# One-step TensorE loop with one gate bank, one buffer for x + q, and input weights in halves

**Profile.** One profiled execution on the slowest core, in us unless ns is written; L12 is line 12 of the kernel. 1 busy time (PEld: TensorE's weight loads), 2 busy tenths in 40 slices (PEclk: granted clock), 3 DMA queues, 4 the chain that ended last, 5 costly groups with the idle time before them and its releaser, 6 DMA issues.

```text
span 187.9 us, 18745 instructions
## 1 busy us (share of the span) xinstructions
PE 170.2 (91%) x8061; PEld 119.6 (64%) x8061; DVE 144.3 (77%) x783; ACT 132.2 (70%) x589; POOL 130.3 (69%) x343
## 2 busy tenths in 40 slices
PE   7675899999999999999999999999999998997920
PEld 6443667677667666777766677766776765655810
DVE  1744788888888888888888888888888884515894
ACT  4443578888888777888888778878887888633620
POOL 2623466888888788878888788887776774373293
PEclk9999999999999999999999999999999999999995
DMA  5901302330003000300030011001900000000006
GB/s 139 362 23 51 127 0 96 117 112 0 0 2 113 0 0 3 112 0 0 3 112 0 2 46 67 0 3 69 261 5 2 0 2 5 2 3 0 0 0 223
DMA packets 5080, 9.69 MB, mean 52 GB/s; under 512 B 1080, under 2 KB 3136, under 8 KB 5056
## 3 DMA queue, kind: packets, MB, share of 16 engines
q1 hardware_dynamic: 4048, 8.76, 14.3%
q10 hardware_dynamic: 1008, 0.68, 1.2%
HBM read 8.36 MB, written 1.08 MB: 50 GB/s over the span
## 4 chain that ended last, share of the span: by engine, by line
PE 66%; DVE 17%; issue 6%; DMA 3%; ACT 3%; POOL 2%; SPq 1%; DVEq 0%; POOLq 0%
PE p_x L542 21%; PE p_x L534 18%; PE p_gru L560 9%; PE p_gru L554 8%; DVE p_x L962 4%; PE p_x L655 4%; DMA wih<-in_w_ih_dram 3%; DVE q L970 2%; ACT t_full L389 2%; DVE p_x L946 2%; DVE base L949 2%; PE p_gru L549 2%; PE p_x L569 1%; DVE p_x L964 1%; DVE p_x L1146 1%
## 5 line engine op out<-in xcount | busy, mean ns | idle before, releaser
L542 PEld LDWEIGHTS p_x<-t_full,coup 128*32 128x32 f32 x4096 | 46.6, 112 | 29.7 <-ACT t_full L389 28.3
L542 PE MATMUL p_x<-t_full,coup 128*32 128x32 f32 x4096 | 59.8, 198 | 2.3 <-issue 1.3
L389 ACT ACTIVATE t_full<-p_x 128x64 f32<-128x64 f32 x127 | 28.4, 224 | 28.9 <-DVE p_x L962 23.9
L534 PE MATMUL p_x<-z,onto 128*32 128x64 f32 x1024 | 42.5, 229 | 2.6 <-issue 1.3
L534 PE MATMUL p_x<-q,onto 128*32 128x64 f32 x1536 | 42.2, 219 | 0.0
L554 PE MATMUL p_gru<-wih,x 128*32 128x192 f32 x528 | 36.0, 329 | 2.6 <-issue 1.4
L560 PE MATMUL p_gru<-whh,hT 128*32 128x192 f32 x528 | 35.9, 333 | 0.3 <-DVE hT L1012 0.3
L344 ACT ACTIVATE dist<-ixb,kon 128x256 f32<-128x256 f32 x64 | 31.9, 501 | 0.1
L534 PEld LDWEIGHTS p_x<-q,onto 128*32 128x32 f32 x1536 | 31.7, 110 | 0.0
L962 DVE SCALAR_TENSOR_TENSOR p_x<-p_x,g 128x64 f32<-128x64 f32 x96 | 21.5, 224 | 9.7 <-PE p_x L542 5.3
L534 PEld LDWEIGHTS p_x<-z,onto 128*32 128x32 f32 x1024 | 24.0, 108 | 7.5 <-issue 2.7
(11 more groups left out here) (120 smaller groups left out, 294.9 us busy)
## 6 DMA issues: line engine op xcount, KB each, us to landing
ixb<-grid_scratch SPq DMA_DIRECT2D x8, 512.0 KB, 3.7
wih<-in_w_ih_dram SPq DMA_DIRECT2D x1, 768.0 KB, 5.9
whh<-in_w_hh_dram SPq DMA_DIRECT2D x1, 768.0 KB, 7.4
out_dram<-drv SPq DMA_DIRECT2D x4, 128.0 KB, 1.8
out_dram<-drv ACTq DMA_DIRECT2D x4, 128.0 KB, 2.0
xT<-in_x_dram SPq DMA_DIRECT2D x1, 448.0 KB, 4.4
coup<-in_coup_t_dram SPq DMA_DIRECT2D x1, 256.0 KB, 3.5
xT<-in_x_dram SPq DMA_DIRECT2D x1, 256.0 KB, 3.0
```

The lines of the kernel that those rows point to most:

```text
L389: nc.scalar.activation(t_full[:, :], src, ACT.Tanh).then_inc(t_ready, 1)
L534: nc.tensor.matmul(bank[s][32 * j:32 * j + 32, :], onto[:, ONTO.index((s, k)), 32 * j:32 * j + 32], source, start=first, stop=False, skip_ ...
L542: ins = nc.tensor.matmul(bank[s][32 * j:32 * j + 32, 32 * rnn:32 * rnn + 32], coup[:, rm, P * rnn + 32 * j:P * rnn + 32 * j + 32], t_full[ ...
```

**Timings so far.**

| what | before |
|---|---|
| time, median of 3 (lowest to highest) | 189.04 us (188.65 to 189.74) |
| the profiled execution: its own time, its span | 189.78 us, 187.9 us |
| busy: TensorE, its weight loads, VectorE, ScalarE, GpSimd | 91%, 64%, 77%, 70%, 69% |
| TensorE waits, 30 to 170 us | 0.6 us for `x1`, 0.3 us for `hT` |
| TensorE waits, 0 to 30 us | issue 1.4, 1.3 and 1.3 us; 1.1 us for `onto`; 1.1 us for `bmov`; 0.6 us for the load of `wih` |
| loads of `wih` and `whh`, 768 KB each, from issue to landing | 5.9 and 7.4 us |
| mean granted TensorE clock | 0.989 of full speed |

**Computes.**

```python
def derivative(q, p, drive, coupling, bias):              # FitzHugh-Nagumo network
    dq = q - q ** 3 / 3.0 - p + drive + jnp.tanh(q) @ coupling.T + bias
    dp = EPSILON * (q + ALPHA - BETA * p)
    return dq, dp
# rk4_step: four derivatives, q and p clipped to +-20; scanned over T = 32 steps

def cell(h, x):                                           # GRU, scanned over T
    gi, gh = x @ W_ih + b_ih, h @ W_hh + b_hh             # [32, 768] each
    r = sigmoid(i_r + h_r); z = sigmoid(i_z + h_z)
    n = tanh(i_n + r * h_n)
    return (1 - z) * n + z * h

# x is [32, 32, 256] (batch, time, feature), cond is [32, 256], all float32
x = x + network(cond, cond, x, coupling, bias)
x = x + gru(cond, x, W_ih, W_hh, b_ih, b_hh)
x = x + grid_sample(x, cond)                              # linear, along the features
x = x + block_attention_layernorm(x, query=cond[1], rms_weight, Wk, Wo, gamma, beta)
```

**Patch.** TensorE's loop body becomes one step, run 32 times. There is one bank for the gates; before the bias of a step starts it anew, ScalarE reads it out with a copy into `xh` (the two parts that VectorE needs) and the tanh into `rz`. The bias moves from the end of a step behind `inject(2)` of the next, and the gate products are cut into pieces of two or four matmuls at other places. x + q has one buffer, `x1`, which ScalarE copies to `x1k` for the later sum. `wih` and `whh` are each loaded as two halves, with waits on the queue between. In step 0 some set-up on VectorE, ScalarE and GpSimd is done later.

```diff
--- before.py
+++ after.py
@@ -139,7 +139,9 @@
         bres = sb("bres", [8, N])
         bprt = sb("bprt", [8, N], BF16)
         bmov = sb("bmov", [P, N], BF16)
-        x1 = sb("x1", [P, 2, W])
+        x1 = sb("x1", [P, W])
+        x1k = sb("x1k", [P, 2, W])
+        xh = sb("xh", [P, 2, 64])
         hT = sb("hT", [P, W])
         hB = sb("hB", [P, W])
         rz = sb("rz", [P, 2, 64])
@@ -202,7 +204,8 @@
         ident = kon[:, K_ID:K_ID + P]
 
         ld_coup, ld_cond, ld_kon = sem("ld_coup"), sem("ld_cond"), sem("ld_kon")
-        ld_grid, ld_ih, ld_hh, ld_bias, ld_att, ld_kb = sem("ld_grid"), sem("ld_ih"), sem("ld_hh"), sem("ld_bias"), sem("ld_att"), sem("ld_kb")
+        ld_grid, ld_hh, ld_bias, ld_att, ld_kb = sem("ld_grid"), sem("ld_hh"), sem("ld_bias"), sem("ld_att"), sem("ld_kb")
+        ld_ih = [sem(f"ld_ih{r}") for r in range(R)]
         ld_first, ld_lb, ld_x, ld_chunk, ld_rest = sem("ld_first"), sem("ld_lb"), sem("ld_x"), sem("ld_chunk"), sem("ld_rest")
         ld_ix = [sem(f"ld_ix{h}") for h in range(8)]
         zeroed, grid_step, grid_ready, grid_out = sem("zeroed"), sem("grid_step"), sem("grid_ready"), sem("grid_out")
@@ -212,11 +215,11 @@
         sq_ready, g3_ready, base_ready, coupled = sem("sq_ready"), sem("g3_ready"), sem("base_ready"), sem("coupled")
         acc_done, p_ready, p_next, p_shown, onto_ready = sem("acc_done"), sem("p_ready"), sem("p_next"), sem("p_shown"), sem("onto_ready")
         z1_ready, z2_ready, z34_ready = sem("z1_ready"), sem("z2_ready"), sem("z34_ready")
-        x1_ready, x2_ready, x2_last, zh_ready = sem("x1_ready"), sem("x2_ready"), sem("x2_last"), sem("zh_ready")
+        x1_ready, x1_kept, x2_ready, x2_last, zh_ready = sem("x1_ready"), sem("x1_kept"), sem("x2_ready"), sem("x2_last"), sem("zh_ready")
         gate_psum, rz_ready, zg_ready, zc_ready, n_ready = sem("gate_psum"), sem("rz_ready"), sem("zg_ready"), sem("zc_ready"), sem("n_ready")
         rn_ready, pre_ready, un_ready, hB_ready, hT_ready = (
             sem("rn_ready"), sem("pre_ready"), sem("un_ready"), sem("hB_ready"), sem("hT_ready"))
-        first_act, warmed = sem("first_act"), sem("warmed")
+        first_act, xh_ready = sem("first_act"), sem("xh_ready")
         middle_act = sem("middle_act")
         h0_ready, un_last, hB_last = sem("h0_ready"), sem("un_last"), sem("hB_last")
         dist_ready, hat_ready, mix_pool, mix_dve = sem("dist_ready"), sem("hat_ready"), sem("mix_pool"), sem("mix_dve")
@@ -241,6 +244,7 @@
         g1_psum = p_x[:, W:2 * W]
         acc_psum = p_x[:, 2 * W:3 * W]
         pu_psum = p_l0[:, 0:W]
+        gates = p_gru[0]
 
 
         SELF = {2: -C, 3: -2 * C, 4: -(C / 3 + LFC[4])}
@@ -273,9 +277,13 @@
             sp.dma_start(xT[:, 0:FIRST, :], x[:, 0:FIRST, :]).then_inc(ld_first, 16)
             sp.dma_start(coup[:, :, :], coup_t).then_inc(ld_coup, 16)
             sp.dma_start(bsrc[:, :], gate_b).then_inc(ld_bias, 16)
-            sp.dma_start(wih[:, :, :, :], w_ih).then_inc(ld_ih, 16)
-            sp.dma_start(whh[:, :, :, :], w_hh).then_inc(ld_hh, 16)
+            sp.dma_start(wih[:, 0, :, :], w_ih[:, 0, :, :]).then_inc(ld_ih[0], 16)
+            sp.dma_start(wih[:, 1, :, :], w_ih[:, 1, :, :]).then_inc(ld_ih[1], 16)
             sp.dma_start(bselw[:, :], kbsel).then_inc(ld_kb, 16)
+            sp.wait_ge(z1_ready, 1)
+            sp.dma_start(whh[:, 0, :, :], w_hh[:, 0, :, :]).then_inc(ld_hh, 16)
+            sp.wait_ge(ld_ih[0], 16)
+            sp.dma_start(whh[:, 1, :, :], w_hh[:, 1, :, :]).then_inc(ld_hh, 16)
             sp.dma_start(xT[:, FIRST:MIDDLE, :], x[:, FIRST:MIDDLE, :]).then_inc(ld_x, 16)
 
             sp.wait_ge(grid_ready, 1)
@@ -353,7 +361,7 @@
             def bias_part(n):
 
                 if n == 0:
-                    act.wait_ge(warmed, 1)
+                    act.wait_ge(coupled, 2)
                     act.wait_ge(ld_bias, 16)
                     nc.scalar.copy(bmov[0:8, :], bsrc[:, :]).then_inc(part_ready, 1)
                 else:
@@ -364,20 +372,25 @@
             def gate_rz(u):
 
                 act.wait_ge(gate_psum, u + 2)
-                nc.scalar.activation(rz[:, :, :].rearrange("p g f -> p (g f)"), p_gru[u_parity[0]][:, 64:192],
+                nc.scalar.copy(xh[:, :, :], gates[:, 0:N].rearrange("p (g f) -> p g f", f=64)[:, 0:4:3, :]).then_inc(xh_ready, 1)
+                nc.scalar.activation(rz[:, :, :].rearrange("p g f -> p (g f)"), gates[:, 64:192],
                                      ACT.Tanh, scale=0.5).then_inc(rz_ready, 1)
-                act.wait_ge(rz_ready, u + 1)
+                act.wait_ge(rz_ready, u + 3)
                 nc.scalar.activation(zg[:, :], rz[:, 1, :], ACT.Copy, bias=0.5, scale=0.5).then_inc(zg_ready, 1)
+
+            def gate_n(u):
                 nc.scalar.activation(zc[:, :], rz[:, 1, :], ACT.Copy, bias=-0.5, scale=0.5).then_inc(zc_ready, 1)
-
-            def gate_n(u):
                 act.wait_ge(pre_ready, u + 1)
                 nc.scalar.activation(ng[:, :], pre[:, :], ACT.Tanh).then_inc(n_ready, 1)
 
-            u_parity = [0]
-
-            def step(t, network, gates, hats):
-                u_parity[0] = t % 2
+            def keep_x(t):
+
+                act.wait_ge(x1_ready, t + 1)
+                if t > 2:
+                    act.wait_ge(x2_ready, t - 2)
+                nc.scalar.copy(x1k[:, (t - 1) % 2, :], x1[:, :]).then_inc(x1_kept, 1)
+
+            def step(t, network, unit, hats):
                 for s in range(1, 5):
                     if network:
 
@@ -400,11 +413,11 @@
                     if s == 1:
                         if network:
                             show_p(t)
-                        if gates:
+                        if unit:
                             gate_rz(t - 2)
-                    if t == 0 and s == 1:
+                    if t == 0 and s == 3:
                         bias_part(0)
-                    if t == 0 and s == 3:
+                    if t == 0 and s == 4:
                         bias_part(1)
 
                         act.wait_ge(ld_kb, 16)
@@ -426,6 +439,8 @@
                     if s == 4:
                         if hats:
                             hat_weight(t - PEEL, 1)
+                        if network and t:
+                            keep_x(t)
 
 
             for t in range(PEEL):
@@ -544,20 +559,20 @@
                                                    start=False, stop=rm == R - 1, skip_group_check=True)
                 ins.then_inc(coupled, 1)
 
-            def gate_bias(par):
-
-                nc.tensor.matmul(p_gru[par][:, 0:N], bselb[:, :], bmov[:, :], start=True, stop=False, skip_group_check=True)
-
-            def gate_x(par, r):
-
-                for j in range(J):
-                    nc.tensor.matmul(p_gru[par][32 * j:32 * j + 32, 0:192], x1[:, par, 32 * r:32 * r + 32],
+            def gate_bias():
+
+                nc.tensor.matmul(gates[:, 0:N], bselb[:, :], bmov[:, :], start=True, stop=False, skip_group_check=True)
+
+            def gate_x(r, first, last):
+
+                for j in range(first, last):
+                    nc.tensor.matmul(gates[32 * j:32 * j + 32, 0:192], x1[:, 32 * r:32 * r + 32],
                                      wih[:, r, j, :], start=False, stop=False, skip_group_check=True)
 
-            def gate_h(par, r):
-
-                for j in range(J):
-                    ins = nc.tensor.matmul(p_gru[par][32 * j:32 * j + 32, 64:256], hT[:, 32 * r:32 * r + 32],
+            def gate_h(r, first, last):
+
+                for j in range(first, last):
+                    ins = nc.tensor.matmul(gates[32 * j:32 * j + 32, 64:256], hT[:, 32 * r:32 * r + 32],
                                            whh[:, r, j, :], start=False, stop=(r == R - 1),
                                            skip_group_check=True)
                 if r == R - 1:
@@ -568,7 +583,7 @@
                 for _ in range(count):
                     nc.tensor.matmul(bank, bselb[:, :], bmov[:, :], start=True, stop=True, skip_group_check=True)
 
-            def step(t, par):
+            def step(t):
 
                 pe.wait_ge(z1_ready, t + 1)
                 inject(1, 0, z[:, 0, :], True)
@@ -576,14 +591,15 @@
                 couple(1)
                 pe.wait_ge(z2_ready, t + 1)
                 pe.wait_ge(clipped, 2 * t + 2)
-                if par:
-                    pe.wait_ge(onto_ready, 2)
+                pe.wait_ge(onto_ready, 2)
                 inject(2, 0, z[:, 1, :], True)
                 inject(2, 1, q1[:, :], False)
+                pe.wait_ge(xh_ready, t + 1)
+                pe.wait_ge(rz_ready, t + 1)
+                gate_bias()
                 pe.wait_ge(x1_ready, t + 1)
-                if par:
-                    pe.wait_ge(ld_ih, 16)
-                gate_x(par, 0)
+                pe.wait_ge(ld_ih[0], 16)
+                gate_x(0, 0, 2)
 
                 pe.wait_ge(t_ready, t * 4 + 2)
                 couple(2)
@@ -592,36 +608,39 @@
```

(100 more changed lines are left out.)

**Forecast.** The prediction took TensorE, 91% busy, as the bound. From 189.0 us it took 3.0 off for the head and added 1.6 for the loop, giving 187.6 us, range 184.9 to 190.6.

**Outcome.** About level: a run takes 0.28% more time than it did.

| | before | after |
|---|---|---|
| time, median of 20 | 188.76 us (188.55 to 189.74) | 189.33 us (188.87 to 190.14) |
| ratio to before | | 1.0028, 95% interval 1.0017 to 1.0039 |
| profiled execution: own time, span | 189.78 us, 187.9 us | 189.0 us, 187.1 us |
| busy: TensorE, its weight loads, ScalarE | 91%, 64%, 70% | 93%, 72%, 77% |

The kernel became 0.57 us slower, a small but clear loss. The two profiles alone would say 0.8 us faster. So profiles are used here to compare stretches, and the times to judge.

A forecast was written before the change was run, and what follows sets the result against it.

The forecast's parts named there:

- -3.0 for the head: Head, before the steady loop: 2.64 us less from two first-pass stalls in step 1, 0.4 us from input weights in halves.
- +1.6 for the loop: Each of 32 steps 0.05 us longer, as TensorE at the moved bias waits for ScalarE's xh copy and rz tanh.
- the 2.64 us forecast for this term: Head, step 1: two of three TensorE stalls, read as first fetches of code, vanish with the one-step body, saving 2.64 us.
- The other 0.4 us: Head: input weights in halves start the gates earlier, 0.6 us of waiting, partly eaten by later recurrent weights; 0.4 us counted.
- TensorE waits for practically nothing: Loop: a step costs about 4.49 us and TensorE, 91% busy and taken as the bound, hardly waits there.
- the count of matmuls is unchanged: Loop: the change leaves TensorE's number of matmuls the same; only 0.05 us more per step was expected, from waiting.
- The strongest other side: Loop: the single bank makes TensorE stand 0.15 us at the bias every step, 4.8 us, giving 190.8 us; slower overall 0.24.

**Why the prediction was wrong.**

The prediction was 187.6 us, faster; the kernel took 189.33 us against 188.76, slower by 0.3%.

**The main cause.** The shorter head was real, and the loop and its end gave it back. In the profiles the head gained 3.75 us, the loop lost 2.19 us and what follows the last coupling lost 0.76 us. In the times the outcome is +0.57 us. If loop and end cost there what they cost in the profiles, the head's gain was about 2.4 us (2.19 + 0.76 - 0.57), an estimate. The forecast was 1.4 us faster: -3.0 for the head, +1.6 for the loop, nothing for the end. Each part missed by about the same: 0.6, 0.6 and 0.76 us. What costs in the loop is the bias matmul at its new place: with it there the third coupling of a step starts 1.19 us behind the second instead of 1.08. That is shown for more than half of the loop's loss, 1.20 of 2.19 us.

**The head, forecast at -3.0 us: the mechanism held, its size did not.** The reading was that TensorE's three stalls of 1.39, 1.31 and 1.33 us are first fetches of code, and that the two in step 1 go away with a one-step body. Two went; one of 1.02 us was left. With only the two-step loop put back the changed kernel took 191.99 us, 0.86% or 1.6 us more, against the 2.64 us forecast for this term. Its profile showed two stalls again, 2.76 us more than the changed kernel's one. So the stalls go with the length of the body; what TensorE fetches or waits for in them no view shows. The other 0.4 us, for the loads in halves, was not tested by itself. In the profiles it looks larger: the load that the first gate product waits for took 4.78 us instead of 5.88, and that product started at 7.44 us instead of 8.54. The stalls and this load together are 4.1 us, of which other waits in the changed head took about 0.4 back.

**The loop, forecast at +1.6 us: the direction right, the cause wrong.** The step went from 4.49 to 4.55 us in steps 3 to 11 and from 4.42 to 4.53 us in steps 24 to 30. The prediction took 0.05 us everywhere, from a wait of TensorE at the bias for ScalarE's copy and tanh, which it saw ending 1.45 us behind the fourth coupling, about when TensorE arrives. There is no such wait in the loop: the tanh ended 1.14 us behind that coupling (91.40 against 90.26 us) and the bias started at 91.61 us, 0.21 us later. The changed kernel with two banks and without both copies still had a step of 4.53 us. That the sum for the loop came near is luck.

What costs is the bias matmul itself. It moved from behind the fourth coupling to between the first and the second. Behind the fourth, with four gate products, it cost nothing visible: the stretch from there to the next first coupling is 1.08 us with it and, in the changed kernel with uncut products, 1.08 us without it. At the new place the matmuls of the second coupling finish later (0.57 us for 0.46), VectorE waits for them (3.9 us in 23 times from 30 to 150 us, against 0.5 us in 2 times before), and the third coupling follows late. The 1.19 us, within 0.01 us, stand in all four kernels profiled with the bias there: cut or uncut products, one or two banks, one-step or two-step loop. The 1.08 us stand in the kernel before, with and without the cut, and in the changed kernel with the bias run once ahead of the loop. That last kernel computes other gates, as it never starts the bank anew; it took 187.79 us, 0.992 of before, and its loop 134.46 us. No run put the bias back behind the fourth coupling of the changed kernel.

**The step that failed first: "TensorE waits for practically nothing".** That came from busy time. The idle time of the weight loads on the same page told otherwise: 28.3 us of waits for the tanh, about 0.3 us ahead of three of the four couplings of each step. The step before is a chain from coupling to q to tanh to coupling, and TensorE's other work lies in the gaps of it. So "the count of matmuls is unchanged" does not settle the time; their places count. With the gate products cut as in the change, six of them behind the fourth coupling, and the bias left there too, the kernel before took 197.6 us, 4.3% more, with the same matmuls. The Trainium skill, "Perfetto Trace Analysis", section "Summary: the profiler window per engine type", says that the end of a TensorE instruction in a profile is an estimate. From 70 to 150 us the changed kernel's TensorE reads 80.00 us busy of 80 while its weight loads read 63.06 us, which agrees with that and does not prove it.

**A term left out: the end of the loop, +0.76 us.** Behind the last coupling nothing covers the longer tail of products and the copy: the last gate products start 2.86 us behind that coupling instead of 2.28. With two banks and no copies it was 2.63 us, so 0.23 us go with the copy and 0.35 us are left with the tail.

**The strongest other side** named a stand at the bias in each step, 190.8 us. The direction was right, the wait it rests on did not occur.

**What is not settled.** Without the bias the loop is still 0.99 us longer than before, all of it ahead of step 24. In steps 3 to 11 the step stays at 4.54 us with the bias out: the stretch from the third to the fourth coupling grows from 1.10 to 1.20 us, where before had 1.15. The later end of the gate products and the copy ahead of `rz` delay that cell and may hold the step, but no run took them away together with the bias. Only for the last steps is the bias shown to be all of the loss (4.53 against 4.42 us).

**What to carry to other kernels.**

When a recurrence goes round several engines, lay out the time between its fixed points and see which gap has room. The same 0.22 us matmul cost nothing visible behind four products, 0.29 us a step behind six (1.37 us, against 1.08 us in kernels with six products and no bias there), and 0.11 us between the first and the second coupling, so cut and place have to be judged together. Read idle time of the weight loads beside TensorE's busy time before calling TensorE the bound. Halving the body of TensorE's loop saved first-pass stalls once, 1.6 us here; weigh that against what the rolled form adds in every step and behind the last one.

**What the runs showed of the hardware.**

TensorE's first pass over the two-step body of the kernel before stopped at even distances. Between the first and second stall lie 126 matmul and 125 weight-load records, between the second and third 125 and 126, 251 in both; columns are start:end, length, then busy us and records of TensorE and of its weight loads.

```profile
10.20:14.20 4.00, 2.67 (x126) 1.88 (x125) 1.75 (x10) 1.57 (x8) 1.43 (x4) 1.00 0.04 10
14.20:18.20 4.00, 2.48 (x125) 1.70 (x126) 1.85 (x11) 1.42 (x6) 1.48 (x4) 1.00 0.10 32
```

The Trainium skill, "Advanced Engine Details and Errata", section "ISA Cache", gives lines of 256 instructions. The 251 records are close to that; instructions that leave no record were not counted, so the trace neither confirms nor refutes the figure. Over all profiles most of these stalls lasted 0.9 to 1.4 us, one 0.5 us and four 1.6 to 2.5 us.

The bias is the only matmul in the loop over all 128 columns, among matmuls of 32. Behind `gate_h`, its weight load began after 0.30 us without a load in the kernel before, in each of the 20 steps from 50 to 140 us (6.1 us together); behind `inject(2)` of the changed kernel no such gap is listed. The Trainium skill, "TensorEngine Tiling (Array Packing)", section "Key Properties", says that a change of tiling mode drains the engine. The gap behind the long products agrees; how much of it is the drain was not measured.

After a stall of 2.20 us in the head of the uncut kernel the granted clock fell to 0.50, the lower of the two levels (1.2 of 2.4 GHz), for some us, and a `couple` group took 0.69 us (at 13.55) instead of 0.46. Columns as above; the third number from the right is the clock.

```profile
10.00:12.00 2.00, 1.78 (x77) 1.69 (x81) 0.82 (x5) 0.64 (x4) 0.00 (x0) 0.75 0.19 58
12.00:14.00 2.00, 2.00 (x88) 1.64 (x80) 0.96 (x6) 1.13 (x5) 1.48 (x4) 0.50 0.00 0
14.00:16.00 2.00, 2.00 (x108) 1.65 (x96) 1.37 (x8) 0.80 (x4) 1.41 (x4) 0.89 0.05 16
```

The same followed the stall of 2.47 us in the changed kernel with the two-step loop, so a stall can cost twice, once by itself and once in what follows. It need not: behind the 2.19 us stall of the kernel with two banks, and behind the 1.02 us of the changed kernel, the clock stayed at 1.00. In the kernel before with cut products the clock already stood at 0.50 from 9 to 11 us, ahead of its first such stall (0.90 us at 10.93); TensorE had been busy for 0.95 us of the two from 7 to 9, with a wait for `wih` among the rest.
